# A convolution through Hadamard transforms: VectorE takes half of the f1 casts in the fill, and the drain is put in another order

**Profile.** How to read it: one execution, slowest core, us unless ns; L and a number is a source line. 1 busy time by engine, 2 the same in 40 slices (tenths; PEclk the granted TensorE clock), 3 DMA queues, 4 the chain that set the end, 5 groups by cost and what they waited for, 6 DMA issues and landing times.

```text
span 2406.6 us, 54169 instructions
## 1 busy us (share of the span) xinstructions
PE 2341.6 (97%) x19465; PEld 1396.9 (58%) x19465; DVE 2165.9 (90%) x4098; ACT 2335.9 (97%) x5127; POOL 2080.4 (86%) x2052
## 2 busy tenths in 40 slices
PE   6899999999999999999999999999999999999995
PEld 4455565556555655555556555655565556555553
DVE  4799999999999999999999999999999999999985
ACT  7999999999999999999999999999999999999983
POOL 6988888888888888888888888888888888888861
PEclk8999999999999999999999999999999999999997
DMA  5255655655656556556565565565655655656446
GB/s 146 80 171 167 181 173 170 184 166 177 180 166 182 174 170 184 168 175 179 166 182 173 171 183 166 177 179 167 182 173 170 184 167 176 179 167 181 141 114 175
DMA packets 800312, 407.01 MB, mean 169 GB/s; under 512 B 12464, under 2 KB 800048, under 8 KB 800048
## 3 DMA queue, kind: packets, MB, share of 16 engines
q1 hardware_dynamic: 800048, 403.56, 56.8%
HBM read 269.29 MB, written 134.22 MB: 168 GB/s over the span
## 4 chain that ended last, share of the span: by engine, by line
ACT 86%; PE 6%; issue 5%; DVE 3%; DMA 0%; POOL 0%; SPq 0%; ACTq 0%
ACT over L318 20%; ACT under L320 18%; ACT ps L317 13%; ACT f1hi L302 10%; ACT f2hi L307 9%; ACT f7hi L326 8%; ACT xhi L295 7%; PE ps L228 1%; PE ps L231 1%; PE ps L229 1%; DVE f7lo L399 1%; PE ps L242 1%; DVE over L386 1%; DVE f2lo L378 1%; PE ps L250 0%
## 5 line engine op out<-in xcount | busy, mean ns | idle before, releaser
L454 POOL TENSOR_TENSOR f<-over,under 128x512 f32<-128x512 f32 x512 | 651.8, 1273 | 271.6 <-DVE over L393 271.6
L228 PE MATMUL ps<-wTlo,f2hi 128*128 128x512 f16 x2048 | 777.0, 379 | 12.3 <-DVE f2lo L378 12.3
L229 PE MATMUL ps<-wThi,f2hi 128*128 128x512 f16 x2048 | 776.9, 379 | 0.0
L386 DVE SCALAR_TENSOR_TENSOR over<-ps,vt,over 128x256 f32<-128x256 f32 x1024 | 495.6, 484 | 191.5 <-ACT under L320 188.7
L231 PE MATMUL ps<-wThi,f2lo 128*128 128x512 f16 x2048 | 609.6, 379 | 0.0
L320 ACT ACTIVATE under<-ps,neg_vt 128x256 f32<-128x256 f32 x1024 | 604.6, 590 | 0.0
L446 POOL TENSOR_TENSOR xlo<-xin,xhi 128x512 f16<-128x512 f32 x512 | 593.5, 1161 | 10.8 <-ACT xhi L295 10.8
L318 ACT ACTIVATE over<-ps,neg_vt,vt 128x256 f32<-128x256 f32 x1024 | 597.7, 584 | 0.0
L471 POOL TENSOR_TENSOR f6lo<-f,f6hi 128x512 f16<-128x512 f32 x512 | 593.8, 1160 | 0.1
L317 ACT ACTIVATE ps<-ps,vt 128x256 f32<-128x256 f32 x1024 | 484.5, 473 | 21.3 <-PE ps L231 18.4
L393 DVE SCALAR_TENSOR_TENSOR over<-ps,neg_vt,over 128x256 f32<-128x256 f32 x1024 | 486.8, 475 | 0.7
(11 more groups left out here) (33 smaller groups left out, 3622.8 us busy)
## 6 DMA issues: line engine op xcount, KB each, us to landing
xin<-in_x_dram SPq DMA_DIRECT2D x256, 512.0 KB, 4.3
xy<-in_x_dram SPq DMA_DIRECT2D x256, 512.0 KB, 6.5
out_dram<-xy SPq DMA_DIRECT2D x256, 512.0 KB, 5.4
under<-in_W_dram SPq DMA_DIRECT2D x2, 256.0 KB, 3.2
h<-in_h_outer_dram SPq DMA_DIRECT2D x1, 64.0 KB, 1.8
ident<-in_eye_dram SPq DMA_DIRECT2D x1, 64.0 KB, 5.6
h<-in_h_inner_dram SPq DMA_DIRECT2D x1, 64.0 KB, 4.0
h32q<-in_h_outer_dram SPq DMA_DIRECT2D x4, 16.0 KB, 3.1
```

The costliest lines, as they stand in the source:

```text
L228: nc.tensor.matmul(bank, f2hi[:, n % 2, k, half, :], wTlo[:, half, :], start=(half == 0), stop=False)
L229: nc.tensor.matmul(bank, f2hi[:, n % 2, k, half, :], wThi[:, half, :], start=False, stop=False)
L454: nc.gpsimd.tensor_tensor(f6[:, n % 2, :, :].rearrange("i k o -> i (k o)"), over[:, n % FR, :, :].rearrange("i k o -> i (k o)"), under[:, ...
```

**Timings so far.**

| what | value |
|---|---|
| median of 3 runs | 2407.12 us (2403.92 to 2407.56) |
| the profiled execution: its own time, its span | 2408.38 us, 2406.6 us |
| busy share: TensorE, VectorE, ScalarE, GpSimd | 97%, 90%, 97%, 86% |
| 20 to 30 us: TensorE, ScalarE, GpSimd busy; granted clock | 7.38, 10.00, 8.94 us; 0.53 |
| 2360 to 2370 us: TensorE, VectorE busy; granted clock; DMA share | 5.64, 3.99 us; 0.53; 0.58 |
| 2370 to 2380 us | 5.95, 5.87 us; 0.79; 0.70 |
| 2380 to 2390 us | 6.58, 5.98 us; 0.83; 0.95 |
| one step 4 (8 matmuls) in the chain at 2358.57 us | 0.62 us |
| one step 5 (two matmuls) in the chain at 2401.34 and 2399.36 us | 0.39 + 0.44, 0.39 + 0.23 us |

**Computes.**

```python
# x: (32, 256, 64, 64); v, T: (2, 64, 64); W: (2, 256, 256); H: Hadamard 64x64, n = 64
f1 = einsum('bchw,wk->bchk', x, H)
f2 = einsum('bchw,hk->bckw', f1, H)
f3 = v[:, None, None, :, :] * f2[None]
f4 = einsum('poc,pbchw->pbohw', W, f3)
f5 = sign(f4) * maximum(abs(f4) - T[:, None, None, :, :], 0.0)
f6 = f5.sum(axis=0)
f7 = einsum('bchw,wk->bchk', f6, H) / n
f8 = einsum('bchw,hk->bckw', f7, H) / n
return f8 + x
```

**Modification.** In the fill VectorE makes the high part of f1 for the odd groups of the first image, ScalarE for the even ones as before. In the drain, from iteration 513 on, VectorE does f7lo before the residual of the group before it. The first four chunks of the last image's x are loaded for the residual into the ring xin (free once step 1 has read all) and stored from it; the other four go to xy, with earlier loads. The last store is split into two halves, and the rotation of PSUM banks for steps 4 and 5 starts with the last image's first group.

```diff
--- before.py
+++ after.py
@@ -41,6 +41,7 @@
     AT_X_HI, AT_X_LO = AT_1 + 3, AT_1 + 3
     TAIL = G + 6
     ALL = B * G
+    LAST = ALL - G
 
     x_v = x.rearrange("b (cb ca) (a h) w -> b (ca a) cb (h w)", ca=CA, a=R)
     out_v = out.rearrange("b (cb ca) (a h) w -> b (ca a) cb (h w)", ca=CA, a=R)
@@ -91,7 +92,7 @@
         S3 = (2, 3, 4, 5)
         S1_FILL = (S1, S4, S5)
         S4_DRAIN, S5_DRAIN = (S4, S1, 2), (S5, S2, 3)
-        DRAIN_4, DRAIN_5 = ALL - G + 2, ALL - G + 1
+        DRAIN_4 = DRAIN_5 = LAST
         W_BANK, VT_BANK = 2, 4
         CONSTS_AT = G // 2
 
@@ -102,6 +103,7 @@
         xin_in = [sem(f"xin_in{k}") for k in range(XS)]
         xy_in = [sem(f"xy_in{k}") for k in range(XS)]
         y_out = [sem(f"y_out{k}") for k in range(XS)]
+        y_last = [sem(f"y_last{k}") for k in range(XS)]
         w_turned = sem("w_turned")
         vt_turned = sem("vt_turned")
         wT_hi = sem("wT_hi")
@@ -114,6 +116,7 @@
         xlo_ready = sem("xlo_ready")
         step1_done = sem("step1_done")
         f1hi_ready = sem("f1hi_ready")
+        f1hi_fill = sem("f1hi_fill")
         f1lo_ready = sem("f1lo_ready")
         step2_done = sem("step2_done")
         f2hi_ready = sem("f2hi_ready")
@@ -147,6 +150,14 @@
         def bank_5(n):
             return S5_DRAIN[(n - DRAIN_5) % 3] if n >= DRAIN_5 else S5
 
+        def in_xin(n):
+
+            return LAST <= n < LAST + CPC * XS
+
+        def on_vector(n):
+
+            return n < G and n % 2 == 1
+
         @block.sync
         def _(sp):
             def chunk(n):
@@ -160,13 +171,27 @@
 
             def load_xy(n):
                 b, k, q = chunk(n)
-                wait_count(sp, y_out[k % XS], 16 * (NCH // XS * b + k // XS))
-                sp.dma_start(xy[:, k % XS, :, :], x_v[b, :, q, :]).then_inc(xy_in[k % XS], 16)
+                if in_xin(n):
+                    sp.wait_ge(xlo_ready, ALL)
+                    sp.dma_start(xin[:, k, :, :], x_v[b, :, q, :]).then_inc(xin_in[k], 16)
+                else:
+                    wait_count(sp, y_out[k % XS], 16 * (NCH // XS * b + (k // XS if n < LAST else 0)))
+                    sp.dma_start(xy[:, k % XS, :, :], x_v[b, :, q, :]).then_inc(xy_in[k % XS], 16)
 
             def store_y(n):
                 b, k, q = chunk(n)
+                if n == ALL - CPC:
+                    for c in range(CPC):
+                        half = slice(c * TPB, (c + 1) * TPB)
+                        sp.wait_ge(y_ready, n + c + 1)
+                        sp.dma_start(out_v[b, :, q.start + c * TPB:q.start + (c + 1) * TPB, :],
+                                     xy[:, k % XS, half, :]).then_inc(y_out[k % XS], 16)
+                    return
                 sp.wait_ge(y_ready, n + CPC)
-                sp.dma_start(out_v[b, :, q, :], xy[:, k % XS, :, :]).then_inc(y_out[k % XS], 16)
+                if in_xin(n):
+                    sp.dma_start(out_v[b, :, q, :], xin[:, k, :, :]).then_inc(y_last[k], 16)
+                else:
+                    sp.dma_start(out_v[b, :, q, :], xy[:, k % XS, :, :]).then_inc(y_out[k % XS], 16)
 
             sp.dma_start(h32[:], h_outer).then_inc(h32_in, 16)
             for n in range(0, CPC * XS, CPC):
@@ -188,10 +213,15 @@
                     load_xin(ahead)
                 if 0 <= n + AT_5 - 1 - CPC < ALL:
                     store_y(n + AT_5 - 1 - CPC)
-                if 0 <= n + AT_5 - 1 + CPC * (XS - 2) < ALL:
+                if 0 <= n + AT_5 - 1 + CPC * (XS - 2) < LAST:
                     load_xy(n + AT_5 - 1 + CPC * (XS - 2))
+                if LAST <= n < LAST + CPC * XS:
+                    load_xy(n)
+                if LAST + CPC * XS <= n + AT_5 + 11 < ALL:
+                    load_xy(n + AT_5 + 11)
             for k in range(XS):
-                sp.wait_ge(y_out[k], 16 * (B * NCH // XS))
+                sp.wait_ge(y_last[k], 16)
+                sp.wait_ge(y_out[k], 16 * (NCH // XS * (B - 1) + (2 if k == XS - 1 else 1)))
 
         @block.tensor
         def _(pe):
@@ -330,7 +360,8 @@
             for n in range(XH):
                 x_hi(n)
             for n in range(CONSTS_AT):
-                f1_hi(n)
+                if not on_vector(n):
+                    f1_hi(n)
                 x_hi(n + XH)
             act.wait_ge(consts_in, 16 * (2 + CA))
             nc.scalar.copy(h32h[:], h32q[:]).then_inc(h_ready, 1)
@@ -364,9 +396,18 @@
 
         @block.vector
         def _(dve):
+            def f1_hi(n):
+                b, g = divmod(n, G)
+                dve.wait_ge(step1_done, n + 1)
+                nc.vector.tensor_copy(f1hi[:, b % 2, :, g * TPB:(g + 1) * TPB, :].rearrange("j r cb ca -> j r (cb ca)"),
+                                      ps[:, bank_1(n), :].rearrange("j (q r) -> j r q", r=R)).then_inc(f1hi_fill, 1)
+
             def f1_lo(n):
                 b, g = divmod(n, G)
-                dve.wait_ge(f1hi_ready, n + 1)
+                if on_vector(n):
+                    dve.wait_ge(f1hi_fill, n // 2 + 1)
+                else:
+                    dve.wait_ge(f1hi_ready, n // 2 + 1 if n < G else n - G // 2 + 1)
                 place = slice(g * TPB, (g + 1) * TPB)
                 nc.vector.tensor_tensor(f1lo[:, b % 2, :, place, :].rearrange("j r cb ca -> j r (cb ca)"),
                                         ps[:, bank_1(n), :].rearrange("j (q r) -> j r q", r=R),
@@ -403,13 +444,18 @@
                 b, g = divmod(n, G)
                 k = g // CPC
                 dve.wait_ge(step5_done, n + 1)
-                if g % CPC == 0:
-                    dve.wait_ge(xy_in[k % XS], 16 * (NCH // XS * b + k // XS + 1))
-                place = xy[:, k % XS, g % CPC * TPB:(g % CPC + 1) * TPB, :].rearrange("p c j -> p (c j)")
+                if g % CPC == 0 and in_xin(n):
+                    dve.wait_ge(xin_in[k], 16 * (NCH // XS * B + 1))
+                elif g % CPC == 0:
+                    dve.wait_ge(xy_in[k % XS], 16 * (NCH // XS * b + (k // XS if n < LAST else 0) + 1))
+                ring = xin if in_xin(n) else xy
+                place = ring[:, k % XS, g % CPC * TPB:(g % CPC + 1) * TPB, :].rearrange("p c j -> p (c j)")
                 nc.vector.scalar_tensor_tensor(place, ps[:, bank_5(n), :], Y_SCALE, place,
                                                ALU.mult, ALU.add).then_inc(y_ready, 1)
 
             for n in range(CONSTS_AT):
+                if on_vector(n):
+                    f1_hi(n)
                 f1_lo(n)
             dve.wait_ge(wT_hi, 1)
             nc.vector.scalar_tensor_tensor(wTlo[:], ps[:, W_BANK:W_BANK + HALF, :], W_SCALE, wThi[:],
@@ -417,13 +463,15 @@
             dve.wait_ge(vt_ready, 2)
             nc.vector.tensor_scalar(neg_vt[:], vt[:], -1.0, None, ALU.mult).then_inc(neg_ready, 1)
             for n in range(CONSTS_AT, G):
+                if on_vector(n):
+                    f1_hi(n)
                 f1_lo(n)
             f2_lo(0)
             dve.wait_ge(neg_ready, 1)
             for n in range(ALL + TAIL):
                 if n + AT_1 - 1 < ALL:
                     f1_lo(n + AT_1 - 1)
-                if 0 <= n + AT_5 - 1 < ALL:
+                if 0 <= n + AT_5 - 1 < ALL and n <= ALL:
                     residual(n + AT_5 - 1)
                 if 0 <= n - 1 < ALL:
                     add_high(n - 1, 1)
@@ -431,6 +479,8 @@
                     f7_lo(n + AT_4 - 1)
                 if 0 <= n - 1 < ALL:
                     add_low(n - 1, 1)
+                if 0 <= n + AT_5 - 1 < ALL and n > ALL:
+                    residual(n + AT_5 - 1)
                 if n < ALL:
                     add_high(n, 0)
                 if n + AT_2 < ALL:
```

**After the run.** The changed kernel takes 2387.26 us (median of 6, 2386.59 to 2388.33), the kernel before 2406.22 us (median of 6, 2403.92 to 2407.56).

A forecast was written before the change was run, and what follows sets the result against it. In the drain a ring of VectorE's residual, f7lo and TensorE filled neither engine. 2363.2 + 9.5 + 13.5 + about 3.5 = 2389.7 against 2402.9 saved 13.2; with store 0.9 and fill about 1, about 14: 2393 us, range 2389 to 2398.5.

The forecast's parts named there:

- main cause: Drain: with f7lo ahead of the residual, the subtraction TensorE waits for no longer waits for step 5; 13.2 us saved.
- Step 4 of the last image: Drain start: step 4 also waits for GpSimd's last f6lo, ending at 2363.1, so it starts at best 1.2 us earlier.
- Five groups at 1.9 us: Drain at about half clock until about 2374: TensorE's step 4 plus step 5 set the pace, 1.01+0.43+0.44; 9.5 us in all.
- Ten groups at 1.35 us: Rest of the drain: VectorE's residual and f7lo, 1.30 us, bound the pace at full clock; 13.5 us in all.
- The last group's own passage: End of the drain: about 3.5 us added for the last group to pass through.
- Half of x from step 1's buffers: Drain: early loads of half of x avoid the busiest slices, but residuals did not wait for x; nothing counted.
- 0.9 us for the halved last store: After the drain's last residual: the last store is half as large, saving an estimated 0.9 of its 3.7 us.
- 1 us in the fill: Fill: ScalarE loses eight casts, but GpSimd's x_lo is nearly continuous, so only about 1 us can be won.
- about 14: Whole kernel: the prediction's stated total saving in us, from drain, last store and fill.

**Why the prediction was wrong, though its direction and its main cause were right.**

**The main cause.** In the drain VectorE did the residual first, then the next f7lo, and the residual waited for a step 5 that an f7lo had released just before. One group took 1.99 us at the full clock, of which 0.70 was that wait; with f7lo first, and x there in time, VectorE runs without a gap at 1.23 us a group. With the order alone changed the kernel took 2394.2 us against 2405.0, 10.8 less. With everything but the order it took 2401.7, 3.2 less. Together they save 17.7 to 19.0 (2387.3 against 2405.0 and 2406.2, the medians of the two sets of runs of the kernel before), more than the 14.0 of the two one by one, as each needs the other. In the traces the drain shrank from 47.6 to 30.6 us; with the order alone it was 36.9, with all but the order 45.0. The forecast had this cause; it failed by the sizes of its terms, above all that of the first five groups (2.7 us).

**Step 4 of the last image could start at best 1.2 us earlier against GpSimd's last work: right.** It started 0.06 us behind GpSimd's last f6lo, where it had been 1.2 us behind.

**Five groups at 1.9 us (TensorE's steps 4 and 5), since the low clock would last as before: wrong, and the largest miss within the drain.** The forecast took the low stretch from the old trace (until about 2374). The granted clock was back at 2.4 GHz after 6.8 us instead of 13.7, with TensorE busy for 3.3 of 4 us instead of 2.6, and the first five steps from f7lo to f7lo (2360.80 to 2367.59) took 6.8 us, not 9.5: 2.7 us.

**The earlier rotation of the PSUM banks had no term, though the 1.9 rests on it.** The 1.9 took for granted that TensorE's next step 4 need not wait. Without the rotation it waits for f7lo, and f7lo for ScalarE's cast behind step 4: with the order alone changed the groups at the low clock were up to 2.44 us apart once the last image had begun, and the same five steps took 9.0 us, with a first low stretch of 10.2. With only the rotation put back to its old start, and the low stretch as short as in the changed kernel (6.8 us), they took 8.1 us, and the kernel 2388.5 instead of 2387.3. So 1.3 us of the gain are the banks' work.

**What ended the low stretch sooner is open.** The Trainium skill, "TensorE: Matmul & The Clock Gate", section "Part 1: The HAM clock gate", says that the throttled state is the default and that activity releases it; the traces agree in part: in five drains with f7lo first the first low stretch was 6.8 us (four of them) and 10.2 us, in three with the residual first 13.7 (two) and 17.1, but in the drain with 17.1 TensorE was in part busier (3.47 of 4 us) than in the kernel before (2.5 to 2.6). The three fell to the low clock again before the last matmul, the five did not. That the denser work is what ended it sooner was not tried by itself.

**Ten groups at 1.35 us, VectorE's two instructions (1.30) being the bound: the bound was right, the size was not.** VectorE's starts are 0.60 to 0.65 us apart although each instruction lasts 0.68, so the pair takes 1.23, not the 1.30 worked out from two chain rows. The ten took 12.3 us (2367.59 to 2379.87), 1.2 less than forecast. The clock was at the full level throughout them; with the residual first it had fallen again, twice in the kernel before. The last group's own passage (its first step 4 to f7lo, and last f7lo to residual) was 3.8 instead of 3.5.

**Half of x from step 1's buffers counted as nothing: wrong as a reading.** That no residual waited for x was true at two microseconds a group, and it was carried over to a pace at which it no longer is. With the new order and banks but x through its old ring, residuals waited 3.6 us for loads and the kernel took 2391.1 us instead of 2387.3: 3.8 us. That kernel also lacks the new fill and the halved last store, which measured nothing and some 0.2 us, so x is the bulk of it; by the drains alone, which leave out the start, it is 4.7 (35.3 against 30.6). The sum itself held a pace that only this part makes possible, so this did not add to the miss.

**0.9 us for the halved last store: right where the queue is empty, wrong here.** With the old order in the drain the tail after the last residual fell from 3.7 to 2.8 us. At the new pace the DMA engines are near full (a share of 0.85 to 1.04 from 2368 to 2380 us), and the tail was 3.55: 0.2 us. That the halves wait behind other transfers is read from their longer landing (3.0 us against 2.3) and was not tried by itself.

**1 us in the fill, with GpSimd as the bound: wrong.** With all the fill's f1 casts given back to ScalarE the changed kernel took 2387.1 us, the same. The work moved from ScalarE, at 1.00 us a group, to VectorE, at 0.96 us a group and behind the constants' low part until 24.3 us. Step 2 began at 32.1 us, against 32.0.

**The sum.** The drain was to lose 14.1 us (13.2 and the store's 0.9) and lost 17.0; 2.7 for the first five groups (clock and banks) and 1.2 for the pace, less 0.3 for the passage and 0.7 for the store, make up that 2.9. The text also took "about 14" of its own 15.1, and started from a median of 2407.1 that became 2406.2. Against that stands the 1 us of the fill. What remains, some 2 us, is how the median of 2406.2 stands above the drain's part: the profiled execution before had 4.541 us an iteration and the others that were traced 4.533 or 4.534, among them kernels whose main loop is the same as before. So the faster pace does not need this change. The runs against which the experiments were timed had medians of 2404.95 and 2405.09; the traced execution, less the 3.4 us of its slower loop, would have taken 2405.0 (an estimate from 2408.38), and against 2405.0 the change saves 17.7, of which the drain is 17.0. How often the kernel before runs its loop at either pace, and why, was not settled.

**What to carry to other kernels.**

In a loop in which one engine does two steps of neighbouring items, put first the one that another engine waits for, and check that what the other step needs is then ready. Give every part of a change its own term, buffers too: a bank that is free earlier was worth 1.3 us here and had none. Before a load is called harmless, hold its ring (compute, store, load) against the new pace, not the old one: here the old pace of 2 us a group hid it and 1.23 did not. A low-clock stretch of the old trace isn't a given of the new one: the first of the drain lasted 6.8 to 17.1 us in the eight drains traced here with different orders and buffers, so it needs a range of its own.

**What the runs showed of the hardware that was not expected.**

- An execution's main loop can run at another pace throughout: 4.541 us an iteration in the profiled execution of the kernel before, against 4.533 or 4.534 in the seven others traced. ScalarE's means differ with it in the whole-span groups: 584 and 577 ns for the `over` activation, before and after.
- The low stretch of the clock does not follow from how busy TensorE is in the same microseconds. With the old order put back into the changed kernel TensorE was busy for 3.47 of the 4 us from 2361 to 2365, more than the 3.27 of the changed kernel from 2357 to 2361, and the clock stayed at 1.2 GHz until about 2372, where there it was back by about 2362:

```profile
2361.00:2365.00 4.00, 3.47 (x20) 2.02 (x18) 2.01 (x4) 1.17 (x2) 0.00 (x0) 0.50 0.38 108
```

  With one trace of each kernel, how much of a stretch's length is chance stays open.
- Two 256 KB stores had a median of 2.3 us to landing where the DMA engines had gaps, and 3.0 us where they had few:

```profile
out_dram<-xy SPq DMA_DIRECT2D x2, 256.0 KB, 2.3
```

```profile
out_dram<-xy SPq DMA_DIRECT2D x2, 256.0 KB, 3.0
```

The first row is of the kernel with the old order put back, the second of the changed one, both from the DMA issues in the drain.
